# Window attention in fp32: by-key scores as four row tiles, its steps written out, maxima in one instruction

### What is the reference?

```python
logits = jnp.einsum('npc,nqc->npq', q_win * scale, k_win)      # 64 windows of an image
_, r_idx = jax.lax.top_k(logits, TOPK)                         # the 4 best windows
...                                                            # 16 pooled keys of each: 64 keys
qp = qw.reshape(n, p2, hw * ww, HEADS, hd)                     # 8 heads of 8 channels
att = jax.nn.softmax(jnp.einsum('npqhc,npkhc->nphqk', qp * scale, k_sel), -1)
out = jnp.einsum('nphqk,npkhc->npqhc', att, v_sel).reshape(n, p2, hw, ww, c)
```

### Which lines change?

By-key scores: a step's eight matmuls of 64 rows, issued as four groups of two, become eight matmuls of 32 rows (two heads each), issued as two groups of four, into four PSUM banks. For that the sums lose their own two banks and go to `ps_a`, with waits that keep them apart from the queries and the turned maxima. The order of a step's groups on TensorE and ScalarE is rewritten. The maxima of a quarter are one VectorE instruction over both banks in place of two. `in_windows` writes all 128 steps out.

```diff
@@ in_windows
-    with eng.Fori(1, NW) as wy:
+    for wy in range(1, NW):
         for i in range(WBODY):
             steps(wy, i, lambda lag: True)
@@ attention
-        pk = pst(ph, "ps_k", [P, 2, WPIX])
-        po = pst(ph, "ps_o", [P, 2, WPIX])
+        pk = pst(ph, "ps_k", [P, 2, 2, WPIX])
...
                 def turn_max(i, u, following):
                     pe.wait_ge(S["max_ready"], done(u, 4, 3))
+                    pe.wait_ge(S["attn_ready"], done(u - 2, 2, 0))
...
-                def by_key(i, u, g):
-                    if g == 0:
+                def by_key(i, u, h):
+                    if h == 0:
                         pe.wait_ge(S["shifted"], done(u))
-                    pe.wait_ge(S["probs_ready"], done(u, 4, g - 1))
-                    h, pair = divmod(g, 2)
-                    for k, rows_of in enumerate(TILES):
-                        mm = nc.tensor.matmul(pk[:, k, :],
-                                              kb[rows_of, i % 4, 2 * pair:2 * pair + 2, :].rearrange("p h k -> p (h k)"),
+                    pe.wait_ge(S["probs_ready"], done(u, 4, 2 * h - 1))
+                    for j in range(4):
+                        rows_of = slice(32 * j, 32 * j + 32)
+                        mm = nc.tensor.matmul(pk[:, j % 2, j // 2, :],
+                                              kb[rows_of, i % 4, 2 * (j % 2):2 * (j % 2) + 2, :].rearrange("p h k -> p (h k)"),
                                               qm[rows_of, i % 2, WPIX * h:WPIX * h + WPIX], start=True, stop=True)
...
-                def sum_up(i, u, h):
+                def sum_up(i, u, h, turned, projected):
+                    if turned:
+                        pe.wait_ge(S["shifted"], done(turned[1]))
+                    if projected and h == 0:
+                        pe.wait_ge(S["q_ready"], done(projected[1]))
...
-                        mm = nc.tensor.matmul(po[32 * j:32 * j + 32, h, :],
+                        mm = nc.tensor.matmul(pa[32 * j:32 * j + 32, h, :],
...
                 def project(wy, i, u):
...
+                    pe.wait_ge(S["attn_ready"], done(u - 4, 2, 1))
...
                 def step(wy, at):
-                    for g in range(4):
-                        if at(1):
-                            by_pixel(*at(1), g)
-                        if g == 0 and at(2):
-                            turn_max(*at(2), at(1))
-                        if g == 1 and at(4):
-                            sum_up(*at(4), 1)
-                        if g == 2 and at(0):
-                            project(wy, *at(0))
-                        if g == 3 and at(3):
-                            sum_up(*at(3), 0)
-                        if at(3):
-                            by_key(*at(3), g)
+                    if at(1):
+                        by_pixel(*at(1), 0)
+                    if at(2):
+                        turn_max(*at(2), at(1))
+                    if at(3):
+                        by_key(*at(3), 0)
+                    if at(1):
+                        by_pixel(*at(1), 1)
+                    if at(4):
+                        sum_up(*at(4), 1, at(2), at(0))
+                    if at(1):
+                        by_pixel(*at(1), 2)
+                    if at(0):
+                        project(wy, *at(0))
+                    if at(3):
+                        by_key(*at(3), 1)
+                    if at(1):
+                        by_pixel(*at(1), 3)
+                    if at(3):
+                        sum_up(*at(3), 0, at(2), at(0))
...
                 def step(wy, at):      # ScalarE: exponentials 0 and 1, keep h=1, keep_q, exponentials 2 and 3, keep h=0
...
-                    for k in range(2):
-                        ins = nc.vector.reduce_max(mx[:, i % 2, 2 * g:2 * g + 2, 4 * k:4 * k + 4, 8],
-                                                   pp[:, k, :, :].rearrange("p t (h k) -> p t h k", h=4), AX.X)
-                    ins.then_inc(S["max_ready"], 1)
+                    nc.vector.reduce_max(mx[:, i % 2, 2 * g:2 * g + 2, :, 8].rearrange("p t (k h) -> p k t h", k=2),
+                                         pp[:, :, :, :].rearrange("p k t (h c) -> p k t h c", h=4), AX.X
+                                         ).then_inc(S["max_ready"], 1)
```

More of the change, by code:

```diff
@@ L967, in attention @@
     CHUNK = 128
-    per_unit = dict(q_done=1, q_ready=1, pixel_scored=4, max_ready=4, max_turned=1, shifted=1, key_scored=4,
+    per_unit = dict(q_done=1, q_ready=1, pixel_scored=4, max_ready=4, max_turned=1, shifted=1, key_scored=2,
                     probs_ready=4, av_done=2, attn_ready=2, keys_ready=1, values_ready=1)
@@ L1068, in _ @@
                     window = NW * wy + HALF * half + w
-                    pool.wait_ge(S["key_scored"], done(u - 4, 4, 3))
+                    pool.wait_ge(S["key_scored"], done(u - 4, 2, 1))
                     nc.gpsimd.tensor_tensor(kb[:, u % 4, :, :], keys[:, n, window, None, :].to_broadcast([P, 4, KEYS]),
@@ L1159, in exps @@
                         act.wait_ge(S["av_done"], done(u - 1, 2, h))
-                    act.wait_ge(S["key_scored"], done(u, 4, g))
-                    nc.scalar.activation(pr[:, h, pair, :, :], pk[:, :, :], ACT.Exp).then_inc(S["probs_ready"], 1)
+                    act.wait_ge(S["key_scored"], done(u, 2, h))
+                    nc.scalar.activation(pr[:, h, pair, :, :], pk[:, pair, :, :], ACT.Exp).then_inc(S["probs_ready"], 1)
                 def keep(wy, i, u, h):
@@ L1168, in keep @@
                     nc.scalar.copy(ao[:, half, h, :, WW * w:WW * w + WW],
-                                   po[:, h, :].rearrange("p (r x) -> p r x", x=WW)).then_inc(S["attn_ready"], 1)
+                                   pa[:, h, :].rearrange("p (r x) -> p r x", x=WW)).then_inc(S["attn_ready"], 1)
                 def keep_q(i, u):
@@ L1175, in step @@
                 def step(wy, at):
[L1176 to L1186, removed]
+                    if at(3):
+                        exps(at(3)[1], 0)
+                        exps(at(3)[1], 1)
+                    if at(4):
+                        i, u = at(4)
+                        keep(wy - (i + 4 >= WBODY), i, u, 1)
+                    if at(0):
+                        keep_q(*at(0))
+                    if at(3):
+                        i, u = at(3)
+                        exps(u, 2)
+                        exps(u, 3)
+                        keep(wy - (i + 3 >= WBODY), i, u, 0)
                 in_windows(act, 5, step)
@@ L1195, in maxima @@
                     dve.wait_ge(S["pixel_scored"], done(u, 4, g))
-                    for k in range(2):
-                        ins = nc.vector.reduce_max(mx[:, i % 2, 2 * g:2 * g + 2, 4 * k:4 * k + 4, 8],
-                                                   pp[:, k, :, :].rearrange("p t (h k) -> p t h k", h=4), AX.X)
-                    ins.then_inc(S["max_ready"], 1)
+                    nc.vector.reduce_max(mx[:, i % 2, 2 * g:2 * g + 2, :, 8].rearrange("p t (k h) -> p k t h", k=2),
+                                         pp[:, :, :, :].rearrange("p k t (h c) -> p k t h c", h=4), AX.X
+                                         ).then_inc(S["max_ready"], 1)
                 def shift(i, u):
-                    dve.wait_ge(S["key_scored"], done(u - 2, 4, 3))
+                    dve.wait_ge(S["key_scored"], done(u - 2, 2, 1))
                     dve.wait_ge(S["max_turned"], done(u))
```

### Where does the old version spend its time?

How to read it: one execution, slowest core, us unless ns; L and a number is a source line. 1 busy time by engine, 2 the same in 40 slices (tenths; PEclk the granted TensorE clock), 3 DMA queues, 4 the chain that set the end, 5 groups by cost and what they waited for, 6 DMA issues and landing times. The chain is left out here.

```text
span 13423.1 us, 177177 instructions
## 1 busy us (share of the span) xinstructions
PE 11985.0 (89%) x61006; PEld 6021.4 (45%) x61006; DVE 7809.1 (58%) x9701; ACT 6245.2 (47%) x8062; POOL 3397.9 (25%) x2078
## 2 busy tenths in 40 slices
PE   7989999899899899899998998998878887788878
PEld 4545444445533255455553454335335553255542
DVE  3445555424555544455553255553489997699992
ACT  2435555303422134355551043222478886688875
POOL 2320000000032233100000001321057773277760
PEclk9999999999999899999999999999989998899999
DMA  4542222497733255422226975333310001200006
GB/s 124 168 155 68 75 75 74 116 229 244 256 112 112 78 151 168 128 77 78 75 68 164 228 275 195 112 111 123 109 41 25 24 23 46 76 25 22 25 16 200
DMA packets 999952, 1500.22 MB, mean 112 GB/s; under 512 B 93424, under 2 KB 887088, under 8 KB 897200
## 3 DMA queue, kind: packets, MB, share of 16 engines
q1 hardware_dynamic: 931504, 1428.12, 35.6%
q10 hardware_dynamic: 68096, 67.12, 1.6%
HBM read 839.98 MB, written 655.10 MB: 111 GB/s over the span
## 5 line engine op out<-in xcount | busy, mean ns | idle before, releaser
L1197 DVE TENSOR_REDUCE a_mx<-ps_p 128x8 f32<-128x512 f32 x2048 | 1320.5, 687 | 1329.7 <-PE ps_p L1092 1329.5
L1161 ACT ACTIVATE a_pr<-ps_k 128x1024 f32<-128x1024 f32 x1024 | 1049.4, 1025 | 844.9 <-PE ps_k L1111 844.9
L1355 PE MATMUL ps_l<-l_v,l_band 128*128 128x512 f32 x2560 | 1109.1, 595 | 90.4 <-DMA l_v<-V 89.9
L1092 PE MATMUL ps_p<-a_kb,a_q 64*128 64x256 f32 x8192 | 1081.5, 383 | 89.6 <-issue 71.5
L1111 PE MATMUL ps_k<-a_qm,a_kb 64*128 64x512 f32 x4096 | 1138.8, 633 | 12.5 <-ACT a_pr L1161 12.5
L1092 PEld LDWEIGHTS ps_p<-a_kb,a_q 64*128 64x128 f32 x8192 | 797.1, 190 | 643.5 <-DVE a_mx L1197 311.0
L532 POOL TENSOR_TENSOR g_xd<-g_xs 128x1280 f32<-128x1280 f32 x64 | 149.5, 2337 | 3438.3 <-DMA g_x<-X 3438.3
L1670 ACT ACTIVATE g_ge<-g_xc,dwb 128x1024 f32<-128x1024 f32 x256 | 280.0, 1140 | 1548.4 <-DVE g_xc L1689 1548.3
L2568 DVE RECIPROCAL den<-den 128x512 f32<-128x512 f32 x256 | 854.9, 3339 | 3.0 <-ACT den L2495 3.0
L2575 DVE RECIPROCAL den<-den 128x512 f32<-128x512 f32 x256 | 853.8, 3335 | 0.0
L1508 ACT ACTIVATE x_sq<-ps_c 128x512 f32<-128x512 f32 x256 | 152.9, 597 | 1457.2 <-PE ps_c L1473 1457.2
(11 more groups left out here) (364 smaller groups left out, 24907.0 us busy)
## 6 DMA issues: line engine op xcount, KB each, us to landing
xs<-IMG SPq DMA_DIRECT2D x192, 1024.0 KB, 4.9
AO<-a_ao SPq DMA_DIRECT2D x128, 1024.0 KB, 7.2
g_xs<-XH SPq DMA_DIRECT2D x64, 1280.0 KB, 6.1
X<-p_x SPq DMA_DIRECT2D x64, 1024.0 KB
XH<-p_xh SPq DMA_DIRECT2D x64, 1024.0 KB, 3.8
V<-p_v SPq DMA_DIRECT2D x64, 1024.0 KB, 3.8
a_xs<-XH SPq DMA_DIRECT2D x64, 1024.0 KB, 9.3
l_v<-V SPq DMA_DIRECT2D x256, 256.0 KB, 11.3
```

Of the source, the lines that this page charges most:

```text
L1092: mm = nc.tensor.matmul(pp[:, k, t, :], q[rows_of, i % 4, px], kb[rows_of, i % 4, :, :].rearrange("p h k -> p (h k)"), start=True, stop=True)
L1161: nc.scalar.activation(pr[:, h, pair, :, :], pk[:, :, :], ACT.Exp).then_inc(S["probs_ready"], 1)
L1197: ins = nc.vector.reduce_max(mx[:, i % 2, 2 * g:2 * g + 2, 4 * k:4 * k + 4, 8], pp[:, k, :, :].rearrange("p t (h k) -> p t h k", h=4), AX.X)
L1355: mm = nc.tensor.matmul(out, matrix(x), source(x), start=(x == 0), stop=(x == 4))
```

### What were the times without the change?

| what | us |
|---|---|
| median of three runs | 13426.72 (13412.26 to 13433.42) |
| profiled execution | 13424.91, span 13423.1 |
| TensorE matmul busy, whole span | 11985.0 (89%) |
| ScalarE exponentials, L1161, x1024 | 1049.4 |
| VectorE maxima, L1197, x2048 | 1320.5 |
| TensorE by-key scores, L1111, x4096 records | 1138.8 |
| TensorE by-pixel scores, L1092, x8192 records | 1081.5 |
| in 1400 to 2400 us (attention, first layer): TensorE, VectorE, ScalarE busy | 962.4, 557.7, 512.8 |
| in 1100 to 1200 us (steps written out): records of L1092 | 284 |
| in 2000 to 2100 us (loop): records of L1092 | 286 |

### What was expected?

TensorE was taken to set the pace at 11.36 us a step, the by-pixel maxima chain close behind at 10.3; 205 us from shorter steps and 160 us from loop stalls led to 13,060 us, between 12,970 and 13,220.

### Faster or slower?

New time over old: 0.9865, so faster.

The changed kernel takes 13,245.92 us (median of four runs, 13,238.77 to 13,252.88), beside 13,430.07 us before; ratio 0.9865, 95% interval 0.9848 to 0.9883. It is faster, by about half of what was forecast (13,060 us). The profiled executions span 13,423.1 and 13,236.9 us, 186.2 us apart.

The account below looks back on a forecast made before the run.

Parts of the forecast that it names:

- the new step: Attention stage: a step falls from 11.36 us to about 10.5, 0.8 less, 205 us over 256 steps.
- the price of the new by-key groups: By-key scores on TensorE: four groups of about 1 us become two; no cost for changing tile height was counted.
- Four tiles together: By-key matmuls on TensorE: four row tiles run at once, so nearly 2 us a step leave TensorE.
- The quarters' chain: By-pixel scores, one PSUM buffer: matmul and maxima alternate, 2.58 us now, 2.50 after, pacing three of four quarters.
- The loop: Ends of the loop body: 14 TensorE issue stalls of 11.4 us, 160 us, removed by writing the steps out.
- The moved waits: Sums sharing PSUM with query and transposes: their waits end before TensorE gets there; no cost was given.
- The slower side: Attention stage: waiting TensorE gets the lower clock, 19.2 us work a step, kernel about 15,270 us; slower had chance 0.05.

### Why the forecast had the direction right and the size twice too large

**Outcome and main cause.** The kernel went from 13,430.07 to 13,245.92 us, and 13,060 had been forecast (12,970 to 13,220). The gain of 184 us comes from both halves of the change, and they overlap: with the loop alone written out the kernel took 13,317.32 us, 118 less than the kernel before, and with everything changed but the loop kept 13,317.81 us, also 118 less. Of the two sizes in the forecast the new step missed most. It was to fall from 11.36 to about 10.5 us, 205 us over 256 steps, and fell to 11.17, 49 us. The cause is the changes of tile height on TensorE that the 32-row by-key matmuls bring. When by-key scores take half of the pixels in 64-row tiles (the other half is left out), so that as many columns stream one after another as with four 32-row tiles, in the same places, banks and order, the step takes 10.55 us and the kernel 13,097.10 us.

**The step of the forecast that failed** was the price of the new by-key groups, which put the change of tile height at nothing. A step has four quarters, each from one group of by-pixel scores to the next. The forecast took the chain from by-pixel scores to their maxima to set the pace "in three of four places", 2.50 us each, and the quarter with the transposes to stay at 2.94 us in TensorE's order. Measured are 3.16 us with the transposes and 2.99 us in the quarter with the projection, where TensorE's order and not the chain sets the pace; the other two are near 2.50. In the kernel before, projection, by-key and by-pixel all used 64-row tiles, the loads of each began 0.16 to 0.43 us before its own matmul, and a group that had such neighbours on both sides took 0.86 us. With 32-row tiles between 64-row ones a by-key group takes 1.07 us, the projection ahead of it 0.96 in place of 0.86, and the by-pixel group behind it loses another 0.1 us, because its load begins only with its own matmul. A step now has nine changes of height, with the half-pixel run and the kernel before six; the three cost 0.62 us a step (11.17 less 10.55), some 0.2 each, and 159 us over 256 steps (149 in the kernels' times). That is nearly all that was missing in the step.

The trace of the kernel before held this price already: there a by-pixel group took 0.96 us ahead of the sums, which use 128 rows, and 0.86 ahead of the projection, and a by-key group behind the sums took 0.97 us, with its load beginning together with its matmul at 1701.42 us. Two smaller slips lie in the same sum. Its terms, three times 2.50 and 2.94, make 10.44 us, 0.92 less than before and not 0.8. And even without the changes of height the quarter with the projection took 2.69 us in TensorE's order, not 2.50; that the half-pixel run's 10.55 us comes so near the forecast's step is in part luck, as its other quarters make up for it.

The Trainium skill, in TensorEngine Tiling (Array Packing), section Key Properties, states: "Changing tiling mode (not just tile) drains the TensorE". The trace agrees: the first weight load behind a change of height begins with its own matmul (1710.52 and 1711.59 us), and without the change 0.16 to 0.43 us ahead of it.

**Four tiles together: right.** By-key busy time fell from 1138.8 to 583.9 us. With the by-key scores back in two 64-row tiles at the new places the step takes 12.26 us and the kernel 13,530.62 us, so the row tiles are worth 1.09 us a step there. From start to start the by-key groups of a step took 3.75 us before and take 2.14 now, so 1.6 of the forecast's near 2 us left TensorE; what it left out was the price at the edges.

**The quarters' chain: right in kind, the size partly by luck.** The two quarters that hold only by-pixel scores and sums wait for the maxima and take 2.47 and 2.55 us, with 2.50 forecast; but 0.1 us of each is a change of height, for the half-pixel run has 2.36 and 2.45. The maxima fell from 1.29 to 1.23 us, 0.06 rather than 0.08.

**The loop: right in kind, too large.** It was sized as 14 stalls of 11.4 us, 160 us, and writing it out alone gave 118. The trace has six stalls in a layer, twelve in all, between the passes alone. The size was right for the first layer, from which it was read (11.3 us on average), but an end in the second costs 8.5; the twelve make 119 us. At each, TensorE is idle for 5.7 to 6.3 us, and then works at the lower clock for some time (0.51 in the one looked at). With the loop put back into the changed kernel the time is 13,317.81 us, 72 us more: an end costs 7.2 us there, and the looped step is 0.09 us shorter. Why was not tried.

**The moved waits: right.** In the long quarters TensorE waits for nothing; for the bank that the sums now share with the queries and the turned maxima it waits twice in the first layer, 1.1 us together. **The slower side**, TensorE at the lower clock through the stage, did not come: in 1200 to 2400 us the granted clock is 1.00 in every window, although TensorE now waits about 0.4 us in two quarters of each step.

### What carries over to other kernels?

Before splitting a matmul into lower row tiles, look at the height of its neighbours on TensorE and count the changes of height in a step: a group of four row tiles between 64-row groups gave 1.07 us in place of 1.71, not 0.86, and slowed its neighbours as well. Price a group by the distance from its start to the next one's start in the trace, beside a like group that already stands at a change of height, and by when its first weight load begins, not by the columns that it streams. For a loop, count the stalls in the waits of every layer: seven passes had six, and an end costs the clock too, not only the wait. When two changes each give 118 us alone and 184 together, neither has a share of its own.

### What did the runs show that was not expected?

At the end of a pass of this loop TensorE had no instruction for 6.17 us, and the granted clock was 0.51 (1.2 GHz) in 1360 to 1370 us, so that a group of 1.03 us took 2.08.

Written out, the changed step is 11.17 us, in the loop 11.08 us: the wait for the maxima at the end of the fourth quarter is 0.42 us in place of 0.33. With the loop put back, both lengths stand in one run, 11.17 us in the steps ahead of the loop and 11.08 in it. Over the 224 steps that were looped that takes some 20 us (0.09 times 224) from what writing out brings; its cause stays open.
